# Decoder layer on eight cores: loads, small scaling work, bias products and the order of work and waits rearranged

### What is the reference?

```python
def decoder_layer(x, ctx, mask):                       # x: (16, 128, 256), ctx: (16, 128, 256), mask: (16, 128)
    # 1. causal self-attention, 16 heads of 16, behind a layer norm with gain and bias
    Xn = (x - mu) * rsqrt(var + 1e-5) * ln_g + ln_b
    Q, K, V = heads(Xn @ Wq + bq), heads(Xn @ Wk + bk), heads(Xn @ Wv + bv)
    A = softmax(where(causal, Q @ K.T / sqrt(16), -inf))
    x = layernorm(x + (A @ V) @ Wo + bo)
    # 2. cross-attention to ctx, keys masked, gated
    xr = x * rsqrt(mean(x * x) + 1e-6) * norm_w
    q, k, v = heads(xr @ wq.T), heads(ctx @ wk.T), heads(ctx @ wv.T)
    a = softmax(where(mask, q @ k.T * 16 ** -0.5, -inf))
    x = layernorm(x + sigmoid(xr @ wg.T) * ((a @ v) @ wo.T))
    # 3. mixture of 8 experts of width 64, two chosen, and a shared expert
    combine = top2_weights(softmax(x @ gate_w.T))
    h = gelu(x @ wd + bd) * combine
    y = h @ wu + combine @ bu + gelu(x @ ws_d.T + bs_d) @ ws_u.T + bs_u
    return layernorm(x + y)
```

### What does the change do?

The five vectors come as ten more columns of the first input tile, so their own transfer is gone. The bias rows come in one transfer of 12 rows issued by ScalarE, in place of three issued by SyncE; a block `group_row`, which ScalarE spreads, selects the three rows of a group, and the bias product takes all 128 partitions. The mask's transfer stands in SyncE's queue behind `wo_a`. The scaling of two weight matrices by the norm's weights moves from GpSimd to ScalarE, in two instructions. Where an instruction has several waits, the one for the event that is expected last is written last. The order of the calls changes on every engine; two `keep_clock` products are added at the start, and two are taken out later.

```diff
-            load(x_in[0][:, :], x[0], x_ld[0])
-            load(x_in[1][:, :], x[1], x_ld[1])
+            load(first_in[:, :], x0_in, x_ld[0])
+            load(x_in[1], x1_in, x_ld[1])
             load(wq[:, 0], wq_in[:, 0], wq_ld[0])
             load(wk[:, :, :], wk_in, wk_ld)
             load(wq[:, 1], wq_in[:, 1], wq_ld[1])
-            sp.wait_ge(rowfill_ok, 1)
-            for h_ in range(PARTS):
-                load(rowt[h_:P:32, :], rows_in, rows_ld)
             load(wv[:, :, :], wv_in, wv_ld)
             load(c_t[:, :, :, :], ctx_in, kv_ld)
             load(wb[:, 2:4], wb_in[:, 2:4], kv_ld)
             load(wo_a[:, :, :], wo_a_in, woa_ld)
+            load(mask_u8[:, :], mask_in, mask_ld)
...
-            act.dma_start(vecs[:, :], vecs_in).then_inc(vec_ld, 16)
-            act.dma_start(mask_u8[:, :], mask_in).then_inc(mask_ld, 16)
+            act.wait_ge(rowfill_ok, 1)
+            act.dma_start(rowt[0:ROWS, :], rows_in).then_inc(rows_ld, 16)
...
-                gp.tensor_tensor(wb[:, 0:2], wb[:, 0:2], nwf[:, :].unsqueeze(1).unsqueeze(3).to_broadcast([P, 2, KC, D]),
-                                 ALU.mult).then_inc(scaled_ok, 1)
...
+            def scale_weights():
+                act.wait_ge(wqg_ld, 16)
+                act.wait_ge(nwf_ok, 1)
+                for k in range(KC):
+                    ac.activation(wb[:, 0:2, k, :], wb[:, 0:2, k, :], ACT.Copy, scale=nwf[:, k:k + 1]).then_inc(scaled_ok, 1)
...
-            def bias_row(dst, row, cols):
-                g = slice(32 * row, 32 * row + PARTS)
-                mm(dst, ones_bf[g, :], high(rowv[g, :])[:, cols], start=True, stop=False, skip_group_check=True)
+            def bias_row(dst, group, cols, start=True):
+                mm(dst, group_row[:, group, :], high(rowv[:, :])[:, cols], start=start, stop=False, skip_group_check=True)
...
             def query_b(b, c):
+                pe.wait_ge(t2_sb[b], 1)
                 if b == 0:
-                    pe.wait_ge(scaled_ok, 1)
-                pe.wait_ge(t2_sb[b], 1)
+                    pe.wait_ge(scaled_ok, KC)
...
             pe.wait_ge(warm_ok, 1)
-            keep_clock(bank(3), 9)
+            keep_clock(bank(3), 11)
             turn_x(0)
             first_mask()
-            keep_clock(GA[1], 1)
-            turn_x(1)
             query_a(0, 0)
             key_a(0)
             query_a(0, 1)
+            turn_x(1)
+            value_a(0, 0)
+            first_maxima()
+            value_a(0, 1)
+            query_a(1, 0)
             key_a(1)
-            first_maxima()
-            value_a(0, 0)
-            value_a(1, 0)
-            value_a(0, 1)
-            value_a(1, 1)
-            query_a(1, 0)
-            turn_maxima(0, 0)
+            key_b(0, 1)
+            key_b(0, 0)
+            turn_maxima(0, 0, 1)
             scores(0, 0)
             subtract(0, 0)
...
+            maxima_half(1, 0, 0)
+            mask_half(1, 0, 1)
             maxima_half(1, 0, 1)
-            mask_half(1, 0, 0)
-            maxima_half(1, 0, 0)
+            gate_b(0, 0)
             out_a(1)
...
-            keep_clock(bank(3), 2)
+            keep_clock(bank(3), 1)
             turn_x2(1)
```

More of the change, by code:

```diff
@@ L36 @@
 PARTS = 3
+GROUPS = 4
+ROWS = PARTS * GROUPS
 ROW = D + BD + NE
@@ L39, with decoder_layer @@
 TAIL = BD + NE + 1
-def decoder_layer(nc, x, ctx_in, mask_in, vecs_in, rows_in, wq_in, wk_in, wv_in, wo_a_in, wb_in, wdn_in, wup_in, out):
+def decoder_layer(nc, x0_in, x1_in, ctx_in, mask_in, rows_in, wq_in, wk_in, wv_in, wo_a_in, wb_in, wdn_in, wup_in, out):
     es = ExitStack()
@@ L67, in decoder_layer @@
         head_of = sb("head_of", [P, HP])
+        group_of = sb("group_of", [P, GROUPS])
+        part_of = sb("part_of", [P, PARTS])
         below = sb("below", [P, 1])
+        group_row = sb("group_row", [P, GROUPS, P], BF16)
         parity = sb("parity", [P, 2])
-        vecs = sb("vecs", [P, 5 * KC])
+        first_in = sb("first_in", [P, D + 5 * KC])
+        vecs = first_in[:, D:]
         mask_u8 = sb("mask_u8", [P, NB * P + NB], U8)
@@ L89, in decoder_layer @@
         mask_row = sb("mask_row", [P, NB, P], BF16)
-        x_in, xc, xn = (each(n, [P, D]) for n in ("x_in", "xc", "xn"))
+        x_in = [first_in[:, 0:D], sb("x_in1", [P, D])[:, :]]
+        xc, xn = (each(n, [P, D]) for n in ("xc", "xn"))
         c_t = sb("c_t", [P, NB, KC, P])
@@ L121, in decoder_layer @@
         GA, GB = ([G[:, b, i, :] for b in range(NB)] for i in range(2))
-        (vec_ld, mask_ld, rows_ld, kv_ld, wk_ld, wv_ld, woa_ld, wqg_ld, wob_ld, wdn_ld, wup_ld) = (
-            sem(n) for n in "vec_ld mask_ld rows_ld kv_ld wk_ld wv_ld woa_ld wqg_ld wob_ld wdn_ld wup_ld".split())
+        (mask_ld, rows_ld, kv_ld, wk_ld, wv_ld, woa_ld, wqg_ld, wob_ld, wdn_ld, wup_ld) = (
+            sem(n) for n in "mask_ld rows_ld kv_ld wk_ld wv_ld woa_ld wqg_ld wob_ld wdn_ld wup_ld".split())
         x_ld, wq_ld, ones_ok = sems("x_ld wq_ld ones_ok")
@@ L127, in decoder_layer @@
         (warm_ok, rowfill_ok, fill_ok, ident_ok, gneg_ok, pattern_ok, mask_ok, keys_ok, nwf_ok, scaled_ok, head_ok, head_row_ok,
-         part_ok) = (sem(n) for n in "warm_ok rowfill_ok fill_ok ident_ok gneg_ok pattern_ok mask_ok keys_ok nwf_ok scaled_ok "
-                     "head_ok head_row_ok part_ok".split())
+         group_row_ok, part_ok) = (sem(n) for n in "warm_ok rowfill_ok fill_ok ident_ok gneg_ok pattern_ok mask_ok keys_ok nwf_ok scaled_ok "
+                     "head_ok head_row_ok group_row_ok part_ok".split())
         (max_mm, nm_ok, s_mm, e_ok) = half_sems("max_mm nm_ok s_mm e_ok")
@@ L189, in rstd, with select_earlier, norm_a @@
                 gp.tensor_tensor(rs[b][:, :], mv[b][:, 1:2], neg_half[:, :], ALU.pow).then_inc(rs_ok[b], 1)
+            def select_earlier():
+                gp.affine_select(out=earlier_query[:, :], in_=earlier_query[:, :], compare_op=ALU.is_ge, fill=BIG,
+                                 base=-OFF, pattern=[[1, EXT]], channel_multiplier=-1).then_inc(pattern_ok, 1)
+            def norm_a(b):
+                rstd(b, mv_r, rs_r, OF_R)
+                rstd(b, mv_a, rs_a, OF_A)
             def ones_beside(b):
@@ L213, in _ @@
             rstd(0, mv_x, rs_x, OF_X)
+            ones_beside(1)
+            ones_beside(0)
+            select_earlier()
             rstd(1, mv_x, rs_x, OF_X)
[L215 to L226, removed]
+            norm_a(0)
+            norm_a(1)
+            rstd(0, mv_b, rs_b, OF_B)
+            rstd(1, mv_b, rs_b, OF_B)
+            rstd(0, mv_c, rs_c, OF_C)
+            rstd(1, mv_c, rs_c, OF_C)
         @block.scalar
@@ L261, in spread_heads, with spread_groups @@
                               ACT.Copy).then_inc(head_row_ok, 1)
+            def spread_groups():
+                act.wait_ge(head_ok, 2)
+                ac.activation(group_row[:, :, :], group_of[:, :].unsqueeze(2).to_broadcast([P, GROUPS, P]),
+                              ACT.Copy).then_inc(group_row_ok, 1)
+            def scale_weights():
[3 more added lines that the diff above has]
+                    ac.activation(wb[:, 0:2, k, :], wb[:, 0:2, k, :], ACT.Copy, scale=nwf[:, k:k + 1]).then_inc(scaled_ok, 1)
             def keys_a(b):
@@ L299, in centre_a @@
             def centre_a(b):
-                act.wait_ge(mv_ok[b], OF_A)
-                below_mean(yc[b], GA[b][:, HALF:HALF + D], mv_a[b][:, 0:1]).then_inc(ya_ok[b], 1)
+                act.wait_ge(mv_ok[b], OF_R)
+                below_mean(yc[b], GA[b][:, HALF:HALF + D], mv_r[b][:, 0:1]).then_inc(ya_ok[b], 1)
             def rms_a(b):
+                act.wait_ge(rs_ok[b], OF_R)
                 act.wait_ge(ya_ok[b], 1)
-                act.wait_ge(rs_ok[b], OF_R)
                 scaled(xr[b], yc[b][:, :], rs_r[b][:, :]).then_inc(ya_ok[b], 1)
@@ L351, in inner_turned @@
             def inner_turned(b, half):
-                act.wait_ge(ht_mm[b][half], 1)
+                act.wait_ge(ht_mm[b][half], 2 - half)
                 if half == 0:
@@ L363, in norm_c @@
             def norm_c(b):
+                act.wait_ge(rs_ok[b], OF_C)
                 act.wait_ge(out_ok[b], 1)
-                act.wait_ge(rs_ok[b], OF_C)
                 scaled(o_out[b], ycc[b][:, :], rs_c[b][:, :]).then_inc(out_ok[b], 1)
-            act.wait_ge(rowfill_ok, 1)
             ac.activation(warm[:, :], neg_half[:, :], ACT.Exp)
-            act.wait_ge(vec_ld, 16)
             centre_x(0)
             norm_x(0)
+            normed_a(0)
+            spread_groups()
             centre_x(1)
             norm_x(1)
-            normed_a(0)
+            keys_a(0)
             normed_a(1)
-            spread_heads()
-            keys_a(0)
-            keys_a(1)
             values_a(0)
             turned_maxima(0, 0)
+            keys_a(1)
+            spread_heads()
             weights(0, 0, 0)
             weights(0, 0, 1)
+            keys_b(0)
+            scale_weights()
+            values_a(1)
+            turned_maxima(0, 1)
             values_b(0)
```

(105 more changed lines are left out.)

53 lines of the change are left out of this document (24 added, 29 removed).

### Where does the old version spend its time?

How to read it: one execution, slowest core, us unless ns; L and a number is a source line. 1 busy time by engine, 2 the same in 40 slices (tenths; PEclk the granted TensorE clock), 3 DMA queues, 4 the chain that set the end, 5 groups by cost and what they waited for, 6 DMA issues and landing times.

```text
span 65.8 us, 1563 instructions; the slowest of 8 cores (64.2 to 66.5 us)
## 1 busy us (share of the span) xinstructions
PE 55.4 (84%) x593; PEld 36.7 (56%) x593; DVE 36.7 (56%) x118; ACT 32.3 (49%) x69; POOL 10.9 (17%) x27
## 2 busy tenths in 40 slices
PE   3997997999499999995869999799599899999400
PEld 1323992979265766673537666544466376788100
DVE  4472778567879803877901498468458317400700
ACT  0939642217400988306158605655693834651460
POOL 5749000006400006000060000003003000000320
PEclk9999999999999999999999999999999999999995
DMA  0726489999940000000000000000000000000022
GB/s 0 192 92 229 44 294 324 264 303 329 316 163 12 10 0 0 0 0 10 0 0 0 0 0 0 10 0 0 5 0 0 0 0 0 0 0 0 0 80 80
DMA packets 2478, 4.54 MB, mean 69 GB/s; under 512 B 540, under 2 KB 1320, under 8 KB 2472
## 3 DMA queue, kind: packets, MB, share of 16 engines
q1 hardware_dynamic: 2184, 4.42, 21.7%
q10 hardware_dynamic: 288, 0.04, 0.4%
HBM read 4.19 MB, written 0.26 MB: 68 GB/s over the span
## 4 chain that ended last, share of the span: by engine, by line
PE 61%; DVE 12%; ACT 12%; issue 5%; DMA 4%; POOL 2%; DVEq 1%; ACTq 0%; POOLq 0%
PE G L636 8%; PE G L795 6%; DMA x_in<-in_x 4%; PE G L907 4%; DVE nm L477 4%; PE G L838 4%; PE G L832 3%; PE S L767 3%; PE G L874 3%; ACT e L295 3%; PE G L686 3%; DVE mask_row L560 3%; PE S L736 3%; PE G L675 3%; PE S L874 3%
## 5 line engine op out<-in xcount | busy, mean ns | idle before, releaser
L477 DVE TENSOR_REDUCE nm<-S 128x8 bf16<-128x1024 f32 x8 | 9.5, 1220 | 2.8 <-PE S L736 2.8
L649 PE MATMUL S<-ones_bf 128*128 128x512 bf16 x16 | 5.9, 521 | 1.1 <-DVE ones_bf L563 1.1
L295 ACT ACTIVATE e<-S 128x1024 f32<-128x1024 f32 x4 | 3.9, 1020 | 1.8 <-PE S L778 1.8
L295 ACT ACTIVATE e<-S,key_bias 128x1024 f32<-128x1024 f32 x4 | 4.2, 1110 | 0.5 <-PE S L778 0.5
L649 PEld LDWEIGHTS S<-ones_bf 128*128 128x128 bf16 x16 | 1.9, 123 | 3.6 <-issue 1.9
L907 PE MATMUL G<-wup,h_t 128*128 128x256 f32 x16 | 3.8, 379 | 0.0
L189 POOL TENSOR_TENSOR rs_b<-mv_b,neg_half 128x1 f32<-128x1 f32 x2 | 1.1, 548 | 15.5 <-DVE mv_b L443 15.5
L189 POOL TENSOR_TENSOR rs_r<-mv_r,neg_half 128x1 f32<-128x1 f32 x2 | 1.1, 548 | 14.7 <-DVE mv_a L496 14.7
L482 DVE STREAM_TRANSPOSE ut<-G 128x512 f32<-128x512 f32 x4 | 2.8, 701 | 1.0 <-PE G L795 1.0
L198 POOL TENSOR_TENSOR wb<-wb,nwf 128x1024 f32<-128x1024 f32 x1 | 1.9, 1894 | 8.6 <-DMA wb<-in_wb 8.6
L500 DVE TENSOR_TENSOR q_b<-G,parity 128x256 f32<-128x256 f32 x4 | 1.7, 415 | 2.9 <-PE G L832 2.9
(11 more groups left out here) (158 smaller groups left out, 129.1 us busy)
## 6 DMA issues: line engine op xcount, KB each, us to landing
wb<-in_wb SPq DMA_DIRECT2D x2, 512.0 KB, 7.8
wup<-in_wup SPq DMA_DIRECT2D x1, 640.0 KB, 12.1
wdn<-in_wdn SPq DMA_DIRECT2D x1, 584.0 KB, 11.3
x_in<-in_x SPq DMA_DIRECT2D x2, 128.0 KB, 2.7
wq<-in_wq SPq DMA_DIRECT2D x2, 128.0 KB, 4.1
wk<-in_wk SPq DMA_DIRECT2D x1, 256.0 KB, 4.6
wv<-in_wv SPq DMA_DIRECT2D x1, 256.0 KB, 5.5
c_t<-in_ctx SPq DMA_DIRECT2D x1, 256.0 KB, 5.9
```

The source lines that it names most:

```text
L295: ac.activation(e[b][:, 2 * j:2 * j + 2, :, :, :].rearrange("p r c a q -> p (r c a q)"), S[:, 2 * j:2 * j + 2, :, :, :].rearrange("p r c a ...
L477: v.tensor_reduce(nm[b][:, 2 * j:2 * j + 2, 0:HP], S[:, 2 * j:2 * j + 2, :, :, :].rearrange("p r c a k -> p r (c a) k"), op=ALU.max, axis= ...
L649: mm(dst.rearrange("p (n k) -> p n k", k=P), ones_bf[:, :], ones_bf[:, :].unsqueeze(1).to_broadcast([P, 4, P]), start=True, stop=True)
```

### How fast was the old version?

| what | value |
|---|---|
| time, three runs | 68.69, 73.55, 68.14 us; median 68.69 us |
| profiled execution, its own time | 68.35 us |
| span of its cores | 64.2 to 66.5 us (the slowest is core 1) |
| mean granted TensorE clock of the cores | 0.985 to 1.000 |
| busy, page (a core with a span of 65.8 us) | TensorE 55.4, VectorE 36.7, ScalarE 32.3, GpSimd 10.9 us |
| chain that ended last, by engine | TensorE 61%, VectorE 12%, ScalarE 12%, issue 5%, DMA 4% |
| bytes | 4.19 MB read and 0.26 MB written by a core |

### What did the forecast say?

TensorE was taken to bound the kernel, nearly always busy from 6 to 61.5 us. Gains of 0.9 + 0.45 + 0.6 + 0.3 + 0.2 less 0.3, about 2.1 of 68.7 us, gave 66.6 us, range 65.2 to 68.4 us.

### Did it help?

The kernel now needs 4.0% less time.

The changed kernel takes 65.45 us (median of 4 runs, 65.0 to 65.61) against 68.41 us (median of 4) for the kernel before. The ratio is 0.960 with a 95% interval of 0.950 to 0.969: faster by about 2.8 us. The profiled execution took 65.55 us; its cores span 62.8 to 63.7 us, where those of before spanned 64.2 to 66.5 us. So the slowest core gained 2.8 us, and the cores also came closer together.

The account below looks back on a forecast made before the run.

Parts of the forecast that it names:

- 1.35 us at the front: Two clock-keeping products and transposes off TensorE's path, 0.9 us (one product before the last stage), plus a closed 0.45 us hole.
- 0.9 us in the second attention: Gate product put into the maxima wait, perhaps 0.6 us, and the norm taken out from behind the gate, 0.3 us.
- 0.2 us of waits: Waits written in another order were to give perhaps 0.2 us.
- 0.3 us of costs: Losses set against the gains: a later x0 by 0.1 us and full-height bias products, at most 0.2 us.
- Full-height bias products cost at most 0.2 us more.: Bias products on TensorE at full height were entered as a cost of at most 0.2 us.
- a hole closed by an earlier mask chain, 0.45 us: TensorE's 0.45 us hole from 15.0 to 19.0 us should close, as the mask chain can start earlier.
- The transfers had no slack: Contradicts the forecast that the transfers leave slack and so should cost nothing.
- ScalarE's scaling costs nothing.: ScalarE takes over the weight scaling, about 1 us, where it is busy 5.09 of 11.60 us; no cost expected.
- The gate product in the maxima wait, 0.6 us.: Gate product put into the 2.35 us maxima wait fills perhaps 0.6 us of TensorE's next hole.
- The norm behind the gate, 0.3 us.: Taking the norm out from behind the gate saves 0.3 us.
- The way to the other side: Values ahead of the first maxima await bias rows and scaling delays exponentials; 1.5 us lost in each, time 69.6 us.

### Why was the prediction right, and where it was not?

The forecast was 66.6 us, faster by 2.1 us; measured were 65.45 us, faster by 2.8 us, ratio 0.960 (0.950 to 0.969).

**The number and the mechanism.** That the number came near is in good part luck. The sum was made of 1.35 us at the front, 0.9 us in the second attention and 0.2 us of waits, less 0.3 us of costs. Of these only the 0.2 us were found in the size given; half of the real gain came from a part that had been entered among the costs.

**The main cause.** Half of the gain is the bias products over all 128 partitions instead of three. Made alone in the kernel before, they brought a ratio of 0.980 (0.974 to 0.985), about 1.4 us; in the changed kernel, products over 12 partitions gave back 1.09 us on all eight cores between the second attention's first maxima and the last norm, and the ratio rose to 0.982. A bias product lasts 0.28 us either way, but with few partitions its weights are not loaded under the product in front, nor those of the next under it: from one bias product to the next 0.84 us passed with 12 partitions and 0.55 us with 128. The Trainium skill, "TensorEngine Tiling (Array Packing)", section Key Properties, says that changing the tiling mode, not just the tile, drains TensorE; a 12-partition product between 128-partition ones fits that, and by that rule the cost is in the neighbours, as the trace shows.

Point by point:

- *Full-height bias products cost at most 0.2 us more.* This step failed, in sign and size: they save 1.1 to 1.4 us. The trace of the kernel before had the reason, not in the product's own length but in the starts of its neighbours: in the last stage the product behind a three-partition bias product starts 0.21 us after it, and the pair behind takes 0.63 us on the chain where an undisturbed pair takes 0.43 us.
- *The front and the last stage, 0.9 us from two clock-keeping products less and transposes out of the way, and at the front a hole closed by an earlier mask chain, 0.45 us.* These steps failed on an undisturbed core. The second attention's maxima start at 28.30 to 28.44 us on the best three cores before and at 28.32 to 28.60 us on the best three after; in the kernel before with nothing but the full-height products they start at 28.09 to 28.21 us. The transfers had no slack: on six of eight cores of the changed kernel TensorE stood idle 0.24 to 0.66 us for a weight transfer with which the chain begins. The two clock-keeping products added at the start were given no price; on the other two cores the chain begins with the eleven that now stand there. And the one taken out of the last stage stood where TensorE waited for ScalarE anyway, 0.29 us behind it. What the front gained, it gained on cores that had been held up: the long mask instruction, 1.39 us on the core that was read, was no cost of the mask work but VectorE blocked by GpSimd's product. It was on five of eight cores, and is on none after.
- *ScalarE's scaling costs nothing.* Right within what the times can tell: given back to GpSimd in the changed kernel, the ratio was 0.957 (0.947 to 0.967) and the time behind the first maxima 0.07 us shorter. Nor did it bring anything that is sure: done alone in the kernel before, 0.995 (0.989 to 1.000), though it removed the blocking from all cores.
- *The gate product in the maxima wait, 0.6 us.* Not seen. From the second attention's first maxima to the query products of tile 1 the profiled slowest cores took 35.87 - 30.65 = 5.22 us before and 34.40 - 29.30 = 5.10 us after, and with the waits put back in their old order it was 5.22 us again. TensorE's hole there was partly filled, but the chain goes through VectorE there, and behind it as well: TensorE now waits 0.58 us for the next pair of maxima, where it had no hole before.
- *The norm behind the gate, 0.3 us.* The chain no longer has its 0.10 us and the 0.19 us of waiting behind it, but 0.35 us in which ScalarE waits for nothing that the profile shows stand between the centring and the next norm. With the scaling back on GpSimd these 0.35 us were gone, for a reason that stays open, and the end came only 0.07 us earlier, because TensorE's next products also need VectorE's output (`o_t`), which is ready 16.82 us after the first maxima in both.
- *Waits in another order, 0.2 us.* Right: with the old order put back in the changed kernel, the time behind the first maxima was 0.23 us longer on all eight cores; a link from ScalarE to TensorE took 0.14 us where the late event's wait is written last and 0.04 us where it is written first. The ratio of the kernel with the old waits, 0.976 against 0.960, would make it more, but the slowest core's span (63.5 to 63.8 us against 63.2 to 63.7 us) doesn't show it.
- *The way to the other side*, values that wait for the bias rows and exponentials that the scaling delays, 1.5 us each, didn't come. The first value product waited 0.35 us on the slowest core and 0.66 us on another, for its weights and not for the rows. The first exponentials started at 14.92 to 15.91 us, where the three undisturbed cores of before had 14.65 to 14.81 us; but the scaling runs behind them (from 17.01 us on) and isn't what delays them.

The 1.57 us behind the first maxima of the second attention are accounted for. Each row differs from the one above by the parts named; the times are the same on all eight cores to 0.02 us.

| kernel | first maxima to tile 1's residual (`z_b`), us | from there to the last norm's statistics, us |
|---|---|---|
| before | 18.35 | 12.49 |
| and full-height bias products | 18.35 | 11.09 |
| and all other parts but the waits | 18.28 | 11.22 |
| and the waits: the changed kernel | 18.12 | 11.15 |

Full height gives 1.40 us. The order of the calls, with the loads and the scaling, gives 0.07 us and costs 0.13 us; with the last stage in its old order the changed kernel was 0.13 us faster there. So of the 0.9 us expected of the gate product and the norm 0.07 us were found; 0.08 us more is what the scaling takes on ScalarE (18.04 us instead of 18.12 us with it back on GpSimd). The waits give 0.16 and 0.07 us. For the 1.2 us ahead of the first maxima no single run gives the price: the blocking was seen, but not its share of the time.

### What carries over to other kernels?

Look at the starts of the neighbours of a small product, not at its length: on a path that TensorE bounded, a product over 12 partitions between full-height ones cost 0.29 us more than the same product padded with zeros to 128. Read the same small instruction on every core before giving it a price; one that is long on some cores only and ends with another engine's instruction was here blocked, not slow. And before filling a hole on one engine, see whether the chain passes through it: a hole beside VectorE's chain moved, and the end didn't. Before taking work out of the front, see what the next product waits for: here it was a weight transfer.

### What was not expected of the hardware?

- The load of a 128-partition product's weights ran under the 128-partition product in front (load at 51.68 us, product at 51.89 us), that of a 12-partition one didn't. Products over 73 partitions in the same stage kept the pace of 128 (two in 0.43 us), so not every lower height costs something; where the limit lies wasn't tried.
- A VectorE instruction over 128 x 2 elements took 1.84 us while GpSimd multiplied 128 x 1024, and 0.16 us without. With the blocking on four cores of the changed kernel, the ratio was the same within its interval.
- Which of two waits is written first changed a link from ScalarE to TensorE by 0.10 us (0.14 us with the late event's wait last, 0.04 us with it first).
